# Weighted values of two attention steps multiplied together, at the end of every second step

## Chip, core and metric

One core of one Trainium2 chip runs the whole program. The metric is the device time of one execution in microseconds (us), as the median of several. TensorE (PE) multiplies, VectorE (DVE), ScalarE (ACT) and GpSimd (POOL) do the elementwise work, and the queue of SyncE (SP) issues the DMAs.

## What is computed

Two layers, each of the form x + layer(group norm of x), on x of shape (16, 384, 32, 32), all in fp32. The first is attention with 12 heads of 32 channels over 1024 positions, the second a clustering layer. Cut to what matters here:

```python
# layer 0, for each of 16 samples, N = 1024 positions, 12 heads of 32 channels
attn = softmax(einsum('bhnd,bhmd->bhnm', q, k) * SCALE, axis=-1)
out  = einsum('bhnm,bhmd->bhnd', attn, v)          # the weighted values
x    = x + proj(out)
# layer 1: f, v = 1x1 convolutions of the normed x; similarity of each position to 16
# centres of its fold, one best centre kept, values averaged by centre and given back
x    = x + conv(clustered(v))
```

## The kernel before

The four engines and the DMA queue each run a program of their own, tied by semaphores. The work is cut into **windows**: window w does the attention of sample w, and in between the projection and the whole second layer of sample w-1, and the normalisation and first products of sample w+1. The first window has no sample behind it, a last short one (`tail`) no attention. The 14 windows in the middle are a loop of 7 turns with two windows each.

A window has 48 **steps** S (`SPAN`): 3 groups of 4 heads, for each group 2 halves of 512 query positions, for each half 8 blocks of 128 key positions. Step S of PE is written out in `window` of the tensor block: two score products `scores(S, 0)` and `scores(S, 1)` (line 660, fp32r, 512 columns), one filler item, `scores(S, 2)`, a filler, `scores(S, 3)`, a filler, `weighted_values(S)` (line 675), and all other fillers of the step. The tables at the top of the file (`DEN_AT`, `QK_AT`, `NUM_AT` and so on) say which filler stands in which step. In most steps the first three fillers are products whose row maximum is wanted (`max`, line 456), then comes one other item, then a fourth `max`, then the rest.

- The scores go to three PSUM banks in turn. ACT reads each in `weights(S, h)` (line 827, exp) and writes `prob`, a ring of three steps. PE may write a score bank when the exp three scores back is done.
- `weighted_values(S)` multiplies the `prob` of step T = S-1 with the values of that key block: 4 fp32 matmuls of 128 rows by 32 columns, one a head, each into its own 32 partitions of the bank `obank`, added up over the 8 key blocks. An fp32 matmul shows as two matmul records in the trace, so the four are 8 records. It waits for the exps of step T, and for `o_copied` where a new half begins. Its last matmul raises `pv_done`.
- ACT waits on `pv_done` in `weights` (the `prob` ring) and in `heads_out` (steps 0, 8, 16, ..., line 836), which copies the finished `obank` out.
- POOL adds the `prob` of each step to `psums` (line 1222, two instructions of 128x1024 a step, none where S % 8 is 0). The exp of step S waits for the sum of step S-3.
- The filler `den` (steps 1, 9, 17, 25, 33, 41) multiplies `psums` with ones (line 566, again 4 fp32 matmuls of 32 columns); POOL's first sum of the new half waits for it. The filler `nm` (steps 5, 13, 21, 29, 37, 45) is a transpose to 16 columns of output (line 484).
- Fillers use four PSUM banks in turn (`RING`); an item waits until DVE or ACT has read the item four places before. DVE reduces each `max` product (line 911) and does its own small chains in between: `channel_moments` (lines 891 to 896) in steps 9 and 15, the group scale (lines 902 to 906), reciprocals (line 1100), the similarity of the second layer.

Of the kernel before, what the change touches and what calls it, by code (L numbers as in the profile page):

```python
# [8 lines left out]
P = 128  # L9
# [3 lines left out]
GROUPS, HPG = 3, 4  # L13
# [3 lines left out]
STEPS = 16  # L17
SPAN = GROUPS * STEPS
# [206 lines left out]
def conv_kernel(nc, x, qkv_t, proj_t, proj_b, wf_t, bf, wv_t, bv, wp_t, bp, alpha, beta, consts, y):  # L225
# [3 lines left out]
    with ctx:  # L229
        def sb(name, shape, dt=f32):  # L230
            return ctx.enter_context(nc.sbuf_tensor(name, shape, dt))

        def sem(name):
            return ctx.enter_context(nc.semaphore(name))
# [28 lines left out]
        vt0 = sb("vt0", [P, 8, C])  # L263
        prob = sb("prob", [P, 6, N])
# [38 lines left out]
        score, work, obank = bank[0:3], bank[3:7], bank[7]  # L303
# [8 lines left out]
        exp_done = sem("exp_done")  # L312
        pv_done = sem("pv_done")
        sum_done = sem("sum_done")
        o_copied = sem("o_copied")
# [3 lines left out]
        freed_act = sem("freed_act")  # L319
# [130 lines left out]
        def _(pe):  # L450
            mm = nc.tensor.matmul
# [21 lines left out]
            def group_stats(out):  # L473
                for k in range(KC):
                    last = mm(out[64:96, 0:2], grp_avg[:, k, :], mv[:, k, :], start=(k == 0), stop=(k == KC - 1))
                return last
# [11 lines left out]
            for i, (kind, a) in enumerate(PRE_WORK):  # L488
# [7 lines left out]
                if kind == "bT":  # L496
                    for k in range(KC):
                        last = nc.tensor.transpose(out[:, k * P:k * P + P], agg[:, k * P:k * P + P], ident)
                elif kind == "bw":
                    pe.wait_ge(freed_act, 1)  # L500
                    for k in range(KC):
                        last = mm(out[:, 0:C], aggt[:, k, :], wp[:, k, :], start=(k == 0), stop=(k == KC - 1))
                elif kind == "gs1":
                    pe.wait_ge(mv0_ready, 1)
                    last = group_stats(out)
                elif kind == "gs2":
                    pe.wait_ge(gb0_ready, 1)
                    last = group_back(out)
                elif kind == "qk":
                    pe.wait_ge(xn_ready, KC)  # L510
                    last = qk_chunk(a // 4, a % 4, out)
                elif kind == "v8":
                    last = value_tile(a, 0, C, out)
                elif kind == "max":
# [3 lines left out]
                    last = max_tile(a, 0, int(half), out)  # L518
                else:
                    pe.wait_ge(negmax, 1)  # L520
                    last = max_rows(out)
                last.then_inc(work_ready, 1)

            def window(win):
# [136 lines left out]
                       qs[0:KROWS, (2 * g + half) % 3, h, :], start=True, stop=True).then_inc(score_ready, 1)  # L661

                def weighted_values(S):
                    T = (S - 1) % SPAN
                    tg, tkb = T // STEPS, T % 8
                    if tkb == 0:
                        pe.wait_ge(o_copied, win.count(6, T // 8))
                    if T == 0:
                        pe.wait_ge(freed_act, win.total(1, 0))
                    if T == 2 * STEPS and win.second:  # L670
                        pe.wait_ge(freed_act, win.freed(win.number(("vb", 7)))[1])
                    pe.wait_ge(exp_done, win.count(192, 4 * S))
                    for h in range(HPG):
                        r = slice(32 * h, 32 * h + 32)
                        last = mm(obank[r, :], vt0[:, tkb, tg * P + 32 * h:tg * P + 32 * h + 32],  # L675
                                  prob[:, (2 * T + h // 2) % 6, (h % 2) * 512:(h % 2) * 512 + 512],
                                  start=(tkb == 0), stop=(tkb == 7))
                    last.then_inc(pv_done, 1)

                for S in range(SPAN):  # L680
                    items = WORK[win.kind][S]
                    if win.attends:
                        scores(S, 0)
                        scores(S, 1)
                    for kind, a in items[0:1]:
                        fill(S, kind, a)
                    if win.attends:
                        scores(S, 2)
                    for kind, a in items[1:2]:
                        fill(S, kind, a)  # L690
                    if win.attends:
                        scores(S, 3)
                    for kind, a in items[2:3]:
                        fill(S, kind, a)
                    if S > 0 and win.attends or S == 0 and win.second:
                        weighted_values(S)
                    for kind, a in items[3:]:
                        fill(S, kind, a)
# [10 lines left out]
        def _(act):  # L709
# [24 lines left out]
            def window(win):  # L734
# [87 lines left out]
                def weights(S, h):  # L822
                    R = S - 3
                    act.wait_ge(score_ready, win.count(192, 4 * S + h + 1))
                    act.wait_ge(pv_done, win.count(48, S - 2))
                    act.wait_ge(sum_done, win.count(84, sums(R + 1 if R % 8 == 0 else R, h // 2)))
                    nc.scalar.activation(prob[:, (2 * S + h // 2) % 6, (h % 2) * 512:(h % 2) * 512 + 512],  # L827
                                         score[(4 * S + h) % 3][:, :], ACT.Exp, scale=SCALE0).then_inc(exp_done, 1)

                def heads_out(S):  # L830
                    H = (S // 8 - 1) % 6
                    half = H % 2
                    act.wait_ge(pv_done, win.count(48, S))
                    if S and win.second:
                        act.wait_ge(work_ready, win.ready(win.number(("proj", 3 * half + 2))))
                    nc.scalar.activation(ao[:, H // 2, half * 512:half * 512 + 512], obank[:, :], ACT.Copy).then_inc(o_copied, 1)
# [446 lines left out]
```

## Time and profile before

| | us |
|---|---|
| runs | 5331.45, 5323.18, 5323.16 |
| median | 5323.18 |
| the profiled execution's own time | 5331.53 |
| its span, first to last instruction | 5329.7 |
| PE busy | 5004.7 (94%) |
| PE weight loads | 2681.4 (50%) |
| DVE busy | 3451.1 (65%) |
| ACT busy | 2384.5 (45%) |
| POOL busy | 3497.8 (66%) |
| mean granted clock of PE | 0.96 |

Busy time of PE is the time covered by modelled matmuls, and matmuls overlap, so a gap of some hundred ns between two starts does not show as idle time. The DMA engines are busy 18% of the time. The granted clock is 1 where the engine runs at 2.4 GHz and 0.5 where it runs at 1.2 GHz.

### The profile page before, as it was taken

How to read it: one execution, taken by the hardware profiler on the slowest of the kernel's cores; microseconds unless marked ns; L12 is line 12 of the kernel's file. 1: busy time of each engine (PE TensorE's matmuls, PEld its weight loads, DVE VectorE, ACT ScalarE, POOL GpSimd, SP SyncE). 2: the span in 40 equal slices, each digit the busy share in tenths (PEclk: the TensorE clock that was granted, in tenths of full speed). 3: DMA queues.
4: the chain of work that ended last, by engine and by line, in shares of the span. 5: the costliest groups of instructions: out<-in, count | busy, mean ns of one | idle time of the engine just before them, and what ended most of it. 6: DMA issues, size and time to landing. Idle time of an engine off the chain costs nothing.

```text
span 5329.7 us, 84030 instructions
## 1 busy us (share of the span) xinstructions
PE 5004.7 (94%) x22265; PEld 2681.4 (50%) x22265; DVE 3451.1 (65%) x5863; ACT 2384.5 (45%) x4855; POOL 3497.8 (66%) x1556
## 2 busy tenths in 40 slices
PE   7899999999999999999999999999999999999987
PEld 3345545455454554545545455454555545555445
DVE  4766676666766667666666666766666576666753
ACT  2544444444444444444444444444444444444442
POOL 1886676666666666666767666666666676666671
PEclk8999999999999999999999999999999999999998
DMA  3221221212112121122111212112121211212100
GB/s 95 58 53 41 56 51 29 63 37 66 45 31 61 33 70 41 31 61 49 54 47 25 70 42 57 42 37 66 33 62 37 59 48 30 65 33 66 31 25 12
DMA packets 118530, 254.86 MB, mean 48 GB/s; under 512 B 35200, under 2 KB 39936, under 8 KB 118016
## 3 DMA queue, kind: packets, MB, share of 16 engines
q1 hardware_dynamic: 118016, 248.88, 18.0%
q8 instruction: 216, 3.54, 0.3%
q14 instruction: 298, 2.44, 0.1%
HBM read 71.01 MB, written 25.17 MB: 18 GB/s over the span
## 4 chain that ended last, share of the span: by engine, by line
PE 77%; DVE 9%; issue 7%; ACT 3%; SPq 1%; POOL 1%; DMA 1%; ACTq 0%; DVEq 0%; POOLq 0%
PE bank L675 13%; PE bank L660 12%; PE bank L456 11%; PE bank L463 9%; PE bank L469 5%; PE bank L588 5%; PE bank L610 4%; PE bank L616 4%; DVE mx L911 3%; PE bank L647 2%; PE bank L635 2%; PE bank L566 2%; ACT prob L827 2%; PE bank L629 1%; PE bank L651 1%
## 5 line engine op out<-in xcount | busy, mean ns | idle before, releaser
L1222 POOL TENSOR_TENSOR psums<-psums,prob 128x1024 f32<-128x1024 f32 x1152 | 2699.2, 2366 | 664.3 <-ACT prob L827 656.2
L911 DVE TENSOR_REDUCE mx<-bank 128x1 f32<-128x512 f32 x3072 | 1997.4, 677 | 812.8 <-PE bank L456 760.4
L827 ACT ACTIVATE prob<-bank 128x512 f32<-128x512 f32 x3072 | 1618.6, 605 | 733.7 <-PE bank L660 690.6
L456 PE MATMUL bank<-ks,qs 96*128 96x512 f32 x3072 | 1410.4, 461 | 74.9 <-DVE mx L911 67.7
L660 PE MATMUL bank<-qs,ks 98*128 98x512 f32 x3072 | 1310.4, 467 | 119.0 <-ACT prob L827 111.0
L1222 POOL TENSOR_TENSOR psums<-prob 128x1024 f32<-128x1024 f32 x192 | 453.7, 2383 | 998.8 <-PE bank L566 918.5
L675 PE MATMUL bank<-prob,vt 128*32 128x512 f32 x6144 | 873.2, 642 | 0.0
L660 PEld LDWEIGHTS bank<-qs,ks 98*128 98x128 f32 x3072 | 577.6, 193 | 568.1 <-ACT prob L827 377.0
L456 PEld LDWEIGHTS bank<-ks,qs 96*128 96x128 f32 x3072 | 601.1, 196 | 387.3 <-DVE mx L911 173.6
L463 PE MATMUL bank<-xn,wqkv 128*128 128x512 f32 x1152 | 550.3, 615 | 13.7 <-DVE mx L911 9.7
L463 PEld LDWEIGHTS bank<-xn,wqkv 128*128 128x128 f32 x1152 | 214.3, 195 | 327.0 <-issue 260.7
L1100 DVE RECIPROCAL rden<-rden 128x128 f32<-128x128 f32 x384 | 360.3, 939 | 18.4 <-ACT rden L765 17.5
L616 PE MATMUL bank<-xn,wf 128*128 128x256 f32 x1152 | 309.0, 418 | 14.1 <-DVE mx L911 11.7
L469 PE MATMUL bank<-wqkv,xn 128*128 128x256 f32 (+2 forms) x1488 | 316.0, 350 | 4.0 <-DVE qst L924 3.5
L469 PEld LDWEIGHTS bank<-wqkv,xn 128*128 128x128 f32 x1488 | 234.6, 194 | 158.0 <-DVE mx L911 88.6
L616 PEld LDWEIGHTS bank<-xn,wf 128*128 128x128 f32 x1152 | 232.5, 209 | 122.6 <-issue 62.4
L610 PE MATMUL bank<-wv,xn 128*128 128x384 f32 x768 | 275.4, 496 | 0.0
L675 PEld LDWEIGHTS bank<-prob,vt 128*32 128x32 f32 x6144 | 123.9, 110 | 294.0 <-ACT prob L827 244.4
L588 PE MATMUL bank<-ao,wproj 128*128 128x512 f32 x576 | 268.5, 603 | 0.1
L782 ACT ACTIVATE sqt<-bank,cols 128x256 f32<-128x256 f32 x192 | 91.0, 474 | 352.4 <-PE bank L616 352.4
L1206 POOL TENSOR_TENSOR rn<-nsq,cst 128x16 f32<-128x16 f32 x64 | 185.8, 2903 | 49.4 <-DVE nsq L1040 49.4
L924 DVE TENSOR_TENSOR qst<-bank,qst 128x512 fp32r<-128x512 f32 x96 | 66.4, 692 | 225.2 <-ACT qst L758 203.9
(117 smaller groups left out, 3910.5 us busy)
## 6 DMA issues: line engine op xcount, KB each, us to landing
ks<-kst SPq DMA_DIRECT2D x576, 128.0 KB, 2.3
qs<-qst SPq DMA_DIRECT2D x1152, 64.0 KB, 2.0
xc<-x SPq DMA_DIRECT2D x75, 512.0 KB, 3.6
xr<-x SPq DMA_DIRECT2D x51, 512.0 KB, 4.5
y<-xr SPq DMA_DIRECT2D x48, 512.0 KB, 3.5
qs<-nmp SPq DMA_DIRECT2D x192, 8.0 KB, 1.8
wqkv<-qkv_t SPq DMA_DIRECT2D x1, 1728.0 KB, 10.1
cst<-consts SPq DMA_DIRECT2D x1, 604.5 KB, 6.3
```

The costliest lines, as they stand in the source:

```text
L456: return mm(out, qs[0:96, half_buf, h, qt * P:qt * P + P], ks[0:96, buf, h, kh * 512:kh * 512 + 512], start=True, stop=True)
L463: last = mm(out[:, :], wqkv[:, k, w0 + g * P:w0 + g * P + P], xn[:, k, n0:n0 + 512], start=(k == 0), stop=(k == KC - 1))
L469: last = mm(out[:, 0:c1 - c0], xn[:, k, t * P:t * P + P], wqkv[:, k, 2 * C + c0:2 * C + c1], start=(k == 0), stop=(k == KC - 1))
L588: last = mm(out[:, :], wproj[:, k, oc * P:oc * P + P], ao[:, k, half * 512:half * 512 + 512], start=(k == 0), stop=(k == KC - 1))
L610: last = mm(out[:, 0:C], xn1[:, k, hf * P:hf * P + P], wv[:, k, :], start=(k == 0), stop=(k == KC - 1))
L616: last = mm(out[:, e * QT:e * QT + QT], wf[:, k, d * P:d * P + P], xn1[:, k, :], start=(k == 0), stop=(k == KC - 1))
L660: mm(score[(4 * S + h) % 3][:, :], ks[0:KROWS, win.ks(g), h, kb * P:kb * P + P], qs[0:KROWS, (2 * g + half) % 3, h, :], start=True, stop=T ...
L675: last = mm(obank[r, :], vt0[:, tkb, tg * P + 32 * h:tg * P + 32 * h + 32], prob[:, (2 * T + h // 2) % 6, (h % 2) * 512:(h % 2) * 512 + 51 ...
L827: nc.scalar.activation(prob[:, (2 * S + h // 2) % 6, (h % 2) * 512:(h % 2) * 512 + 512], score[(4 * S + h) % 3][:, :], ACT.Exp, scale=SCAL ...
L911: return v.tensor_reduce(mx[:, half, i, m % 2:m % 2 + 1], out[:, :], AX.X, ALU.max)
L1100: ins = v.reciprocal(r, r)
L1222: nc.gpsimd.tensor_tensor(psums[:, p, :], so_far, prob[:, (2 * S + p) % 6, :], ALU.add).then_inc(sum_done, 1)
```

## The change

`weighted_values` is called only in even steps, and then does two steps of `prob`, T = S-2 and T = S-1, one after the other: 8 fp32 matmuls of 32 columns (16 records) without anything between them. In step 0 these are steps 46 and 47 of the window before. `pv_done` goes up once for a pair, so 24 times in a window, and ACT's two waits count in pairs.

```diff
                 def weighted_values(S):
-                    T = (S - 1) % SPAN
-                    tg, tkb = T // STEPS, T % 8
...
-                    pe.wait_ge(exp_done, win.count(192, 4 * S))
-                    for h in range(HPG):
...
+                    for T in ((S - 2) % SPAN, (S - 1) % SPAN):
+                        tg, tkb = T // STEPS, T % 8
+                        if tkb == 0:
+                            pe.wait_ge(o_copied, win.count(6, T // 8))
...
+                        if T % 2 == 0:
+                            pe.wait_ge(exp_done, win.count(192, 4 * S))
+                        for h in range(HPG):
+                            r = slice(32 * h, 32 * h + 32)
+                            last = mm(obank[r, :], vt0[:, tkb, tg * P + 32 * h:tg * P + 32 * h + 32],
+                                      prob[:, (2 * T + h // 2) % 6, (h % 2) * 512:(h % 2) * 512 + 512],
+                                      start=(tkb == 0), stop=(tkb == 7))
                     last.then_inc(pv_done, 1)
...
-                    if S > 0 and win.attends or S == 0 and win.second:
+                    if S % 2 == 0 and (S > 0 and win.attends or S == 0 and win.second):
                         weighted_values(S)
...
-                    act.wait_ge(pv_done, win.count(48, S - 2))
+                    act.wait_ge(pv_done, win.count(24, (S - 1) // 2))
...
-                    act.wait_ge(pv_done, win.count(48, S))
+                    act.wait_ge(pv_done, win.count(24, S // 2))
```

How the order on PE moves, at two places of the first window (the pattern is the same in all). Line 675 of before is line 677 of the changed kernel. First the end of step 10 (even) and step 11 (odd), before:

```order
L456 MATMUL bank<-ks,qs 128x512
L675 MATMUL bank<-prob,vt 32x512 x4
L463 MATMUL bank<-xn,wqkv 128x512 x3
L456 MATMUL bank<-ks,qs 128x512
L660 MATMUL bank<-qs,ks 128x512 x2
L456 MATMUL bank<-ks,qs 128x512
L660 MATMUL bank<-qs,ks 128x512
L456 MATMUL bank<-ks,qs 128x512
L660 MATMUL bank<-qs,ks 128x512
L456 MATMUL bank<-ks,qs 128x512
L675 MATMUL bank<-prob,vt 32x512 x4
L456 MATMUL bank<-ks,qs 128x512
```

The same place on PE in the changed kernel:

```order
L456 MATMUL bank<-ks,qs 128x512
L677 MATMUL bank<-prob,vt 32x512 x8
L463 MATMUL bank<-xn,wqkv 128x512 x3
L456 MATMUL bank<-ks,qs 128x512
L660 MATMUL bank<-qs,ks 128x512 x2
L456 MATMUL bank<-ks,qs 128x512
L660 MATMUL bank<-qs,ks 128x512
L456 MATMUL bank<-ks,qs 128x512
L660 MATMUL bank<-qs,ks 128x512
L456 MATMUL bank<-ks,qs 128x512 x2
L660 MATMUL bank<-qs,ks 128x512 x2
```

Step 10 now holds eight matmuls of weighted values, and step 11 goes from its third maximum straight to its fourth. The second place is step 9 on PE, where `den` (line 566) follows the weighted values before:

```order
L456 MATMUL bank<-ks,qs 128x512
L675 MATMUL bank<-prob,vt 32x512 x4
L566 MATMUL bank<-psums,cst 32x512 x4
L456 MATMUL bank<-ks,qs 128x512
L660 MATMUL bank<-qs,ks 128x512 x2
```

and step 9 on PE in the changed kernel:

```order
L660 MATMUL bank<-qs,ks 128x512
L456 MATMUL bank<-ks,qs 128x512
L566 MATMUL bank<-psums,cst 32x512 x4
L456 MATMUL bank<-ks,qs 128x512
L660 MATMUL bank<-qs,ks 128x512 x2
```

Here `den` stands alone between two products of full width, and it is issued earlier in the step by one set of weighted values. On DVE, POOL and the DMA queue the order of the instructions stays as it was.

## Rows read from the trace of the kernel before

**Rows 1.** The page, busy time: busy us, share of span, instructions.

```profile
PE 5004.7 (94%) x22265; PEld 2681.4 (50%) x22265; DVE 3451.1 (65%) x5863; ACT 2384.5 (45%) x4855; POOL 3497.8 (66%) x1556
```

**Rows 2.** Waits of PE, longest two: us in total, times, longest us.

```profile
PE bank L660 <- ACT prob L827: 111.0, 153, 5.0
PE bank L456 <- DVE mx L911: 67.7, 68, 5.6
```

**Rows 3.** Groups of instructions: busy us, mean ns of one, idle before.

```profile
L675 PE MATMUL bank<-prob,vt 128*32 128x512 f32 x6144 | 873.2, 642 | 0.0
```

**Rows 4.** Timeline, one set of weighted values: start us, us, engine, line, instruction.

```profile
2005.49 0.40 PE L456 MATMUL bank<-ks,qs 96*128 96x512 f32 x1
2005.82 1.06 PE L675 MATMUL bank<-prob,vt 128*32 128x512 f32 x8
2006.81 2.84 PE L588 MATMUL bank<-ao,wproj 128*128 128x512 f32 x6
...
2007.78 0.19 PEld L588 LDWEIGHTS bank<-ao,wproj 128*128 128x128 f32 x1 [0.24 <-issue]
2008.21 0.19 PEld L588 LDWEIGHTS bank<-ao,wproj 128*128 128x128 f32 x1 [0.24 <-issue]
...
2009.73 0.63 PE L660 MATMUL bank<-qs,ks 98*128 98x512 f32 x2
2010.20 0.40 PE L456 MATMUL bank<-ks,qs 96*128 96x512 f32 x1
```

**Rows 5.** Timeline, weighted values followed by the transpose of an nm item.

```profile
1999.48 1.06 PE L675 MATMUL bank<-prob,vt 128*32 128x512 f32 x8
...
2000.48 0.28 PE L484 MATMUL bank<-cst,nmx 128*16 128x128 f32 x1
```

**Rows 6.** Timeline, step 9 of the sixth window, PE, DVE and POOL.

```profile
1698.36 1.07 PE L675 MATMUL bank<-prob,vt 128*32 128x512 f32 x8
...
1699.24 1.04 PE L566 MATMUL bank<-psums,cst 128*32 128x512 f32 x8
...
1699.62 0.16 DVE L895 TENSOR_TENSOR msq<-mv 128x3 f32<-128x3 f32 x1
1699.81 0.16 DVE L896 TENSOR_TENSOR mv<-mv,msq 128x3 f32<-128x3 f32 x1
...
1700.21 0.50 PE L456 MATMUL bank<-ks,qs 96*128 96x512 f32 x1
1700.39 2.35 POOL L1222 TENSOR_TENSOR psums<-prob 128x1024 f32<-128x1024 f32 x1 [9.75 <-PE bank L566]
```

**Rows 7.** Timeline, steps 10 and 11 of the same window, DVE and PE.

```profile
1704.28 0.83 DVE L902 SCALAR_TENSOR_TENSOR gst<-gst 32x1 f32<-32x1 f32 x1
...
1713.74 0.50 PE L456 MATMUL bank<-ks,qs 96*128 96x512 f32 x1 [0.60 <-DVE mx L911]
...
1715.14 0.82 PE L480 MATMUL bank<-gst,cst 32*128 32x2 f32 x6 [0.90 <-DVE mx L911]
```

**Rows 8.** Timeline, steps 15 and 16 of the same window, POOL, DVE and PE.

```profile
1740.97 4.67 POOL L1222 TENSOR_TENSOR psums<-psums,prob 128x1024 f32<-128x1024 f32 x2 [1.14 <-ACT prob L827]
...
1741.94 1.43 DVE L895 TENSOR_TENSOR msq<-mv 128x3 f32<-128x3 f32 x1
...
1743.40 2.27 DVE L896 TENSOR_TENSOR mv<-mv,msq 128x3 f32<-128x3 f32 x1
...
1746.32 0.50 PE L456 MATMUL bank<-ks,qs 96*128 96x512 f32 x1 [2.87 <-DVE mx L911]
```

**Rows 9.** Stretches: length, busy us PE, PEld, DVE, ACT, POOL, clock, DMA share, GB/s.

```profile
104.60:335.20 230.60, 208.47 (x939) 102.19 (x938) 161.16 (x260) 118.77 (x228) 201.91 (x90) 0.95 0.24 60
1702.70:1715.90 13.20, 11.41 (x55) 5.74 (x52) 12.82 (x21) 5.06 (x10) 12.29 (x7) 1.00 0.13 40
1746.30:1757.00 10.70, 9.93 (x45) 5.35 (x49) 5.95 (x11) 5.31 (x11) 1.64 (x1) 0.84 0.51 113
1785.00:1795.00 10.00, 7.92 (x35) 4.42 (x33) 9.46 (x11) 6.57 (x14) 8.43 (x4) 1.00 0.19 57
```

More of the change, by code:

```diff
@@ L663, in weighted_values @@
                 def weighted_values(S):
-                    T = (S - 1) % SPAN
-                    tg, tkb = T // STEPS, T % 8
[L666 to L671, printed above, removed]
-                    pe.wait_ge(exp_done, win.count(192, 4 * S))
-                    for h in range(HPG):
[L674 to L677, printed above, removed]
+                    for T in ((S - 2) % SPAN, (S - 1) % SPAN):
+                        tg, tkb = T // STEPS, T % 8
+                        if tkb == 0:
+                            pe.wait_ge(o_copied, win.count(6, T // 8))
+                        if T == 0:
+                            pe.wait_ge(freed_act, win.total(1, 0))
+                        if T == 2 * STEPS and win.second:
+                            pe.wait_ge(freed_act, win.freed(win.number(("vb", 7)))[1])
+                        if T % 2 == 0:
[5 more added lines that the diff above has]
+                                      start=(tkb == 0), stop=(tkb == 7))
                     last.then_inc(pv_done, 1)
```

## The prediction

> **What bounds the kernel now.** I read the busy times first: PE is busy 94% of the span, POOL 66%, DVE 65%, ACT 45% [rows 1]. Then the waits of PE: 111.0 us for exps of ACT and 67.7 us for reductions of DVE [rows 2], in places that come again in every window. So PE sets the time nearly everywhere, and other engines at a few places. The weighted values themselves never wait (0.0 idle before them in 6144 records) [rows 3]. What is left is what a set of them costs beside its own streaming; for that I read starts, not ends, in the timeline of one set [rows 4].
>
> An fp32 pass of 512 columns takes 0.43 us: two weight loads of line 588 are that far apart (2007.78 and 2008.21). An fp32r product takes 0.235 us: two of them from 2009.73 to 2010.20. From the start of the maximum product ahead of the set (2005.49) to that of the second score product behind the projection (the pair at 2009.73) lie 4.24 us. In them stand two fp32r products (0.47; the one at 2009.73 is the end point), six passes of the projection (2.57) and, as the four heads run side by side, two passes of weighted values (0.86). That is 3.90, so **about 0.33 us are lost in going into the narrow set and out of it**: 0.33 less 0.235, so 0.10, on the way in (2005.49 to 2005.82), 0.13 from 2005.82 to 2006.81 beside 0.86, and 0.10 more before the projection runs evenly. A set thus holds PE for 0.86 + 0.33 = 1.19 us.
>
> **The change, part by part.** *Joining two sets.* Where `den` follows a set, the two narrow groups start 0.88 us apart (1698.36 to 1699.24), almost the bare 0.86 [rows 6]. A second set of the same shape can thus follow the first at 0.88 or less: eight matmuls take 2 x 0.86 + 0.33 = 2.05 us in place of 2.38, 0.33 saved for a pair. There are 24 pairs in a window, of three kinds. In 6 the odd step has `den`: it used to share way in and way out with the set ahead of it and now pays its own, so the pair saves almost nothing; I take 0.01 (0.88 less 0.86, halved). In 6 the odd step has the transpose of `nm`, with 16 columns. From set to transpose the start-to-start time is 1.00 us, as if to a wide product, not 0.88 as to `den` [rows 5]. Alone between wide products it may pay nothing or the 0.33; between 0 and 0.33 saved I take 0.22, nearer the upper end since the row looks like the one to a wide product. The other 12 save 0.33. A window: 12 x 0.33 + 6 x 0.22 + 6 x 0.01 = 5.3 us.
>
> The Trainium skill, TensorEngine Tiling (Array Packing), section on the key properties of tiling modes, says that a change of tiling mode drains the engine while another tile of the same mode does not. By that rule a transpose of 16 columns that counts as a narrow tile pays way in and out by itself, the six `nm` pairs save nothing, and a window gives 4.0 instead of 5.3; the sum below would end 20 us higher, near 5303. The trace here speaks half against that, by the 1.00 us.
>
> *Moving the sets.* The set of odd steps (T even) moves one step later: an odd step gets 1.19 us shorter on PE, the even step behind it longer by 0.86. Where PE is the bound at both, only the sum counts. Where something else holds PE between the end of an odd step and the set of the next even step, and that something began before the removed set, the 1.19 us turn into waiting and the 0.86 are still to be paid. Three such places:
>
> - Step 16. DVE's two tiny instructions of `channel_moments` in step 15 take 1.43 and 2.27 us and end with POOL's two sums (1740.97 plus 4.67 is 1745.64), and PE waits 2.87 us for DVE behind them [rows 8]. POOL's start hangs on an exp of step 15, ahead of the removed set. Lost: 1.2 us.
> - Steps 10 and 11. DVE is busy 12.82 of 13.20 us [rows 9], and PE waits 0.60 and 0.90 us for it at the end of step 11 [rows 7]. Lost again 1.2. Against that stands a gain: `den` in step 9 comes earlier, at most by 0.88, and by about half of that since its buffer is freed by a reduction that ends near 1698.7; POOL's sums start that much sooner, and line 902 of DVE, which takes 0.83 us and ends with POOL's pair (1700.39 plus two times 2.35 is 1705.09), ends sooner by 0.45. Lost: 0.75.
> - Steps 20 to 23. DVE has 9.46 and ACT 6.57 of 10.00 us busy and PE only 7.92 [rows 9]; the saving of about one and a half pairs, 0.5 us, goes into waiting.
>
> I add 0.2 for short odd steps elsewhere in which ACT cannot finish its exps. Together 2.65 us a window. The long stall of step 0 (up to 5.0 us in [rows 2], in windows that open a turn of the loop) I cost at nothing: ACT's last item of step 47 stands behind the removed set, so it moves earlier with PE.
>
> *The waits.* `pv_done` in `weights` costs nothing: for odd S it now asks for the set at the end of step S-1, and PE issues that set ahead of the scores which the same exp needs anyway. If that order were not there, every exp of an odd step would come up to a set later. `heads_out` waits for a longer set in steps 8, 16, ..., but is followed by a step without `o_copied` being asked for, since the new half begins two steps later. DMAs are neither added nor passed.
>
> *The first window.* It takes 230.60 us for 48 steps, 4.8 a step, with POOL busy 201.91 [rows 9]; two sums of 2.35 are 4.7. POOL sets it and I give it no gain. 15 windows are left.
>
> **The sum.** 15 x (5.3 - 2.65) = 40 us. The profiled execution took 5331.5, which gives 5291.5; it lies 8.3 us above the median of the runs, 5323.2, and against that the forecast is **5283 us**.
>
> **The rivals.**
> - *All of it is kept.* DVE, POOL and ACT do not hold PE at those places, or move with it: 15 x 5.3 = 80 us, 5243. For it: PE is 94% busy. Against: the 67.7 us of waits for DVE [rows 2].
> - *More clock loss.* After the stall of step 16 the granted clock is 0.84 of full over 10.7 us [rows 9], so some of it ran at 1.2 and the rest at 2.4 GHz; that is 1.7 us of work lost. Longer stalls at steps 12 and 16 could bring one more such stretch a window: 15 x 1.7 = 26 us back, 5309. Against: both places have low clock already.
> - *Absorbed.* Odd steps become short enough that POOL (4.7 us of sums a step) or DVE sets more of them; then within 10 us of before, about 5320. For it: DVE and POOL are at 65%. Against: a pair of steps averages 13 us and the sums of a pair need 9.4.
> - *DVE caught behind POOL in step 9: slower.* Lines 895 and 896 run in 0.16 us each there, at 1699.62 and 1699.81, since POOL starts only at 1700.39, behind `den` [rows 6]. In step 15 the same two take 1.43 and 2.27 with POOL at work [rows 8]. If the earlier `den` lets POOL start before 1699.62 (that needs 0.77 us of the 0.88), both wait for its sums, until 1704.2 in place of 1699.97: 4.2 us on DVE, which is full from there to step 12. 15 x 4.2 = 63 us against the 40: 5346. Against: the buffer of `den` is freed near 1698.7, so it can gain only about 0.45 and POOL starts near 1699.95, just behind line 896. The point from which it decides is thus some 0.15 us away. The Trainium skill, SBUF — State Buffer, in the part on the two sides of SBUF, gives the reason as a rule: VectorE and GpSimd share a pair of ports that one instruction holds alone to its end, also for VectorE instructions with two SBUF inputs. The durations in step 15 agree with that.
> - *The change doesn't join them.* If the second set pays the way in and out again, nothing is saved and the losses stay: 15 x 2.45 = 37 us slower, 5360. The 0.88 us to `den` speak against it.
>
> **How the numbers follow.** My forecast (a gain between 15 and 65 us) 0.50, all kept 0.12, more clock loss 0.13, absorbed 0.11, caught behind POOL 0.12, not joined 0.02. A measurement of this kernel can tell about 0.2%, 10.6 us. Faster: 0.50 + 0.12 + 0.13 = 0.75; same 0.11; slower 0.14. The range takes in the full gain with the upper price of the `nm` pairs (15 x 6.0 would be 90, so 85 with a little kept back: 5238) and above reaches past "absorbed" to 5334, 11 us over the median; outside are the two slower cases.
>
> **What the profile after would show.** The set of weighted values as one group of 16 records of about 1.9 us, next start 2.0 us behind its first. `den` directly behind a maximum product. The wait of PE for DVE at step 16 about 4 us in place of 2.87; lines 895 and 896 in step 9 still 0.16 each. Mean granted clock 0.95 to 0.96. Wrong would be: 895 or 896 in step 9 above 1 us; a gap of over 1 us between the two sets; waits of PE for ACT well above 111 us.

## The result, and the profile after

The changed kernel takes 5367.12 us in the median of 4 runs (5359.99 to 5370.27), the kernel before 5323.17 (4 runs): a ratio of 1.0079, 95% interval 1.0062 to 1.0097. It is 44 us **slower**, where 40 us faster had been forecast. The profiled execution of after is the fastest of its four and that of before the slowest of its own, so the two spans, 5358.2 and 5329.7, are only 28.5 us apart.

The page after, busy times, to be read beside [rows 1]:

```profile
PE 4945.4 (92%) x22265; PEld 2744.1 (51%) x22265; DVE 3431.4 (64%) x5863; ACT 2379.0 (44%) x4855; POOL 3502.7 (65%) x1556
```

PE is busy 59 us less and the span is longer: PE saved work and waits more. The waits of PE after (us in total, times, longest), beside [rows 2]:

```profile
PE bank L456 <- DVE mx L913: 95.4, 91, 5.2
PE bank L660 <- ACT prob L829: 80.3, 126, 2.6
PE bank L660 <- issue: 44.5, 6, 8.1
PE bank L463 <- DVE mx L913: 24.2, 21, 1.8
...
PE bank L588 <- DVE mx L913: 13.6, 15, 0.9
```

Waits for DVE have grown: 95.4 after 67.7 in front of the maxima, 24.2 and 13.6 in front of two fillers that had 9.7 and none before. Waits for ACT have shrunk (80.3 after 111.0); that isn't the work of the joined sets in general, since a version below with all of them but the one of step 0 shows 105.9. The joined set in the timeline (start us, us, engine, line, instruction):

```profile
1976.37 0.39 PE L456 MATMUL bank<-ks,qs 96*128 96x512 f32 x1
1976.69 1.92 PE L677 MATMUL bank<-prob,vt 128*32 128x512 f32 x16
1978.55 0.38 PE L469 MATMUL bank<-wqkv,xn 128*128 128x128 f32 x1
```

From the start of the joined set to the next matmul lie 1.86 us, in place of twice 0.99 [rows 4]. The joining itself works as forecast.

What decides is where steps got shorter. The following table comes from the starts of the first score product of each step, averaged over the 14 windows of the loop: the change of an odd step, of the even step behind it, and of both, in us, after less before.

```
odd, even step    odd    even    both  |  odd, even step    odd    even    both
 1, 2           -0.92    0.86   -0.07  |  25, 26          -1.11    0.74   -0.37
 3, 4           -0.00    0.72    0.72  |  27, 28          -1.19    0.12   -1.07
 5, 6           -0.01    0.52    0.51  |  29, 30          -0.01    0.86    0.84
 7, 8           -0.53    0.80    0.28  |  31, 32          -1.14    0.86   -0.28
 9, 10          -0.01    1.37    1.37  |  33, 34          -0.90    0.71   -0.19
11, 12           0.05    1.21    1.26  |  35, 36          -1.19    0.86   -0.33
13, 14           0.00    0.79    0.79  |  37, 38          -1.20    0.85   -0.35
15, 16          -0.81    1.09    0.28  |  39, 40          -1.18    0.93   -0.26
17, 18          -0.87    1.16    0.29  |  41, 42          -0.89    0.85   -0.04
19, 20          -1.64    0.89   -0.75  |  43, 44          -1.18    0.86   -0.32
21, 22          -1.18    1.81    0.63  |  45, 46          -0.00    0.80    0.79
23, 24          -3.87    0.86   -3.01  |  47, 0            1.66   -0.79    0.88
```

Two groups stand out. From step 31 to 44 the forecast nearly comes true: most odd steps are 1.14 to 1.20 us shorter, those with `den` 0.9, and the even ones about 0.86 longer, so that a plain pair gives 0.26 to 0.33. But steps 3, 5, 9, 11, 13, 29 and 45 did not get shorter at all though a whole set left them, while the even steps behind pay for it. The pairs 3 to 14, 29 and 30, 45 and 46 cost 6.6 us a window together; steps 19 to 26 give back 3.5.

The clock has a part in both. The granted clock, taken step by step and averaged over the same 14 windows, says for how long PE ran at 1.2 GHz: in steps 10 to 12 for 4.9 us a window before and 9.0 after, in steps 23, 25 and 37 for 7.6 before and 2.0 after. At half speed half of that time is lost work. So some 2.1 of the 2.6 us that the pairs 9 to 12 cost are clock, and some 2.8 us a window came back in steps 23, 25 and 37 (estimates from those clocks).

**Step 5 of the seventh window**, first after (it starts at 2003.70), on PE, DVE and ACT; in brackets stands the idle time ahead of an instruction and what ended it:

```profile
2003.66 0.60 ACT L760 ACTIVATE qst<-bank 128x512 fp32r<-128x512 f32 x1 [3.98 <-PE bank L463]
...
2004.29 0.69 DVE L926 TENSOR_TENSOR qst<-bank,qst 128x512 fp32r<-128x512 f32 x1 [3.64 <-ACT qst L760]
...
2004.90 0.68 DVE L913 TENSOR_REDUCE mx<-bank 128x1 f32<-128x512 f32 x1
...
2005.62 0.19 DVE L916 TENSOR_REDUCE nmx<-mx 128x16 f32<-128x32 f32 x1
2005.72 1.88 DVE L913 TENSOR_REDUCE mx<-bank 128x1 f32<-128x512 f32 x3
2005.86 0.09 PEld L484 LDWEIGHTS bank<-cst,nmx 128*16 128x16 f32 x1 [0.62 <-DVE nmx L916]
...
2006.46 0.50 PE L456 MATMUL bank<-ks,qs 96*128 96x512 f32 x1 [0.32 <-DVE mx L913]
2007.05 0.30 PEld L588 LDWEIGHTS bank<-ao,wproj 128*128 128x128 f32 x2 [0.41 <-DVE mx L913]
```

and the same step before (it starts at 1997.59):

```profile
1997.55 0.60 ACT L758 ACTIVATE qst<-bank 128x512 fp32r<-128x512 f32 x1 [3.13 <-PE bank L463]
...
1998.18 0.69 DVE L924 TENSOR_TENSOR qst<-bank,qst 128x512 fp32r<-128x512 f32 x1 [2.93 <-ACT qst L758]
...
1998.79 0.68 DVE L911 TENSOR_REDUCE mx<-bank 128x1 f32<-128x512 f32 x1
...
1999.51 0.19 DVE L914 TENSOR_REDUCE nmx<-mx 128x16 f32<-128x32 f32 x1
1999.61 1.88 DVE L911 TENSOR_REDUCE mx<-bank 128x1 f32<-128x512 f32 x3
...
2000.95 0.30 PEld L588 LDWEIGHTS bank<-ao,wproj 128*128 128x128 f32 x2 [0.27 <-DVE mx L911]
2000.95 2.84 PE L588 MATMUL bank<-ao,wproj 128*128 128x512 f32 x6
```

The four banks of the fillers are the tie. The projection (line 588) is written into the bank of the second maximum of the step, and DVE can read that only after the low part of q of step 4, the last maximum of step 4 and the first of step 5. It starts 3.36 us after the step's first product before (2000.95 less 1997.59) and 3.35 after (2007.05 less 2003.70). **DVE's reads paced this step in both kernels.** Before, the set of weighted values lay in that time; after, PE stands in front of the same reads.

DVE isn't short of time here. It stood idle for 2.93 us before the low part of q (3.64 after), until ACT had copied the product of line 463, which PE makes at the end of step 4. The chain thus starts with PE's own product at the end of the even step, goes over ACT's copy and DVE's queue of reads, and comes back to PE 3.4 us into the odd step. What PE does in between, with the set or without it, doesn't change its length. That is how an engine that is 65% busy can hold one that is 94% busy. Over the whole kernel before, DVE stands 203.9 us in this one wait:

```profile
DVE qst L924 <- ACT qst L758: 203.9, 92, 6.0
```

The view had said it, in the row of the weight load, whose idle time before ended with "DVE mx" at 2000.95. The matmul of the same instant shows no idle time, since the modelled end of the maximum product ahead of it reaches over the wait. In step 3 the two paths are within 0.1 us of each other before (the projection starts 4.30 us after the step's first product and 4.22 us in the changed kernel, where it waits for DVE), so a removed set gives nothing there either.

### The profile page after: what moved, and what is told of

It reads as the page before. It is cut to its first block, busy times and chain, and to the rows that moved or that the text cites. A ratio compares the mean times of both kernels' runs of the same rounds, so it can differ in the third digit from the quotient of the medians.

```text
span 5358.2 us, 83946 instructions
## 1 busy us (share of the span) xinstructions
PE 4945.4 (92%) x22265; PEld 2744.1 (51%) x22265; DVE 3431.4 (64%) x5863; ACT 2379.0 (44%) x4855; POOL 3502.7 (65%) x1556
## 3 DMA queue, kind: packets, MB, share of 16 engines
q8 instruction: 222, 3.64, 0.3%
## 4 chain that ended last, share of the span: by engine, by line
PE 77%; DVE 10%; issue 7%; ACT 3%; SPq 1%; POOL 1%; DMA 1%; DVEq 0%; ACTq 0%; POOLq 0%
PE bank L677 13%; PE bank L660 12%; PE bank L456 11%; PE bank L463 9%; PE bank L588 5%; PE bank L610 5%; DVE mx L913 5%; PE bank L469 4%; PE bank L616 4%; PE bank L647 2%; PE bank L635 2%; PE bank L629 2%; PE bank L566 2%; PE bank L622 1%; PE bank L651 1%
## 5 line engine op out<-in xcount | busy, mean ns | idle before, releaser
L456 PE MATMUL bank<-ks,qs 96*128 96x512 f32 x3072 | 1409.7, 463 | 99.2 <-DVE mx L913 95.4
L660 PE MATMUL bank<-qs,ks 98*128 98x512 f32 x3072 | 1329.4, 473 | 126.7 <-ACT prob L829 80.3
L660 PEld LDWEIGHTS bank<-qs,ks 98*128 98x128 f32 x3072 | 588.6, 197 | 568.2 <-ACT prob L829 330.6
L677 PE MATMUL bank<-prob,vt 128*32 128x512 f32 x6144 | 785.7, 631 | 1.0 <-ACT prob L829 1.0
L463 PE MATMUL bank<-xn,wqkv 128*128 128x512 f32 x1152 | 540.7, 606 | 28.2 <-DVE mx L913 24.2
L677 PEld LDWEIGHTS bank<-prob,vt 128*32 128x32 f32 x6144 | 166.8, 114 | 412.0 <-issue 311.3
L616 PE MATMUL bank<-xn,wf 128*128 128x256 f32 x1152 | 284.8, 394 | 8.7 <-DVE mx L913 6.3
L588 PE MATMUL bank<-ao,wproj 128*128 128x512 f32 x576 | 271.5, 609 | 15.4 <-DVE mx L913 13.6
L616 PEld LDWEIGHTS bank<-xn,wf 128*128 128x128 f32 x1152 | 220.1, 195 | 75.9 <-issue 32.1
L925 DVE TENSOR_TENSOR kst<-bank,kst 128x512 fp32r<-128x512 f32 x96 | 66.3, 691 | 228.0 <-ACT kst L760 211.6
```

What stands on the lines that cost most here:

```text
L456: return mm(out, qs[0:96, half_buf, h, qt * P:qt * P + P], ks[0:96, buf, h, kh * 512:kh * 512 + 512], start=True, stop=True)
L463: last = mm(out[:, :], wqkv[:, k, w0 + g * P:w0 + g * P + P], xn[:, k, n0:n0 + 512], start=(k == 0), stop=(k == KC - 1))
L588: last = mm(out[:, :], wproj[:, k, oc * P:oc * P + P], ao[:, k, half * 512:half * 512 + 512], start=(k == 0), stop=(k == KC - 1))
L616: last = mm(out[:, e * QT:e * QT + QT], wf[:, k, d * P:d * P + P], xn1[:, k, :], start=(k == 0), stop=(k == KC - 1))
L660: mm(score[(4 * S + h) % 3][:, :], ks[0:KROWS, win.ks(g), h, kb * P:kb * P + P], qs[0:KROWS, (2 * g + half) % 3, h, :], start=True, stop=T ...
```

## The experiments

Two theories of the loss. **A**: the loss sits in single odd steps that the reads of the filler banks pace, so that a set taken out of them saves nothing and costs 0.86 us in the even step behind. **B**: the change costs a little everywhere, by larger bursts or a lower clock. A theory **C** asks what part the seam between two windows has (steps 47 and 0, +0.88 in the table). All times below are medians; ratios are to the kernel before in the same runs. Where single places are joined, the edit is this, with `JOIN` the set of even S in which two steps are multiplied together; `pv_done` then counts single steps again, as before:

```diff
-                def weighted_values(S):
-                    T = (S - 1) % SPAN
+                def weighted_values(S, T):
...
-                    pe.wait_ge(exp_done, win.count(192, 4 * S))
+                    if not (S in JOIN and T % 2):
+                        pe.wait_ge(exp_done, win.count(192, 4 * S))
...
-                    if S > 0 and win.attends or S == 0 and win.second:
-                        weighted_values(S)
+                    if (S > 0 and win.attends or S == 0 and win.second) and (S + 1) % SPAN not in JOIN:
+                        if S in JOIN:
+                            weighted_values(S, (S - 2) % SPAN)
+                        weighted_values(S, (S - 1) % SPAN)
```

### Joined only where nothing was lost

```diff
+JOIN = {2, 16, 18, 20, 22, 24, 26, 28, 32, 34, 36, 38, 40, 42, 44}
```

> Two steps are joined only at S = 2, 16 to 28 (even) and 32 to 44 (even); at all other places one set per step as before. Theory A (buffers): the loss of the change comes from single odd steps, 3, 5, 7, 9, 11, 13, 29 and 45, in which the fourth filler now reaches its wait for DVE's read of the last item of the step before, because the set that stood there is gone. Then the places joined here give what their steps gave in the changed kernel, summed over the pairs -5.8 us a window (3.0 of it in steps 23 and 24, where clock may play in), 14 windows: about 82 us faster than before, 5241, and between 5235 and 5265. Theory B (the change costs everywhere a little: lower clock, larger bursts): some of the loss stays, 5323 to 5345.

Measured: 5247.08 us (5244.94 to 5249.76), ratio 0.9851 (0.9834 to 0.9867), 79 us faster than the 5326.16 of before in the same runs. Steps 3 to 10, 29, 30, 45 and 46 are within 0.02 us of before, the pairs from 31 to 44 within 0.13 us of the changed kernel. That is theory A's number (5241, between 5235 and 5265); B, 5323 to 5345, is out. Not each of the 15 places pays: the pairs 1 and 2, 15 and 16, 17 and 18 and 21 and 22 are 0.15, 0.88, 0.17 and 0.63 us longer than before here too.

### The complement

```diff
+JOIN = {4, 6, 8, 10, 12, 14, 30, 46}
```

> The complement: joined only at S = 4, 6, 8, 10, 12, 14, 30 and 46. Theory A: these pairs cost 0.72, 0.51, 0.28, 1.37, 1.26, 0.79, 0.84 and 0.79 us in the changed kernel, 6.6 a window, 14 windows: 92 us slower than before, 5415 (5390 to 5420), far more than the change itself. Theory B: less than the change, 5323 to 5345.

Measured: 5442.49 us, ratio 1.0217 (1.0198 to 1.0237), 116 us slower, far more than the change itself. It is also more than A's 92 and above A's range, 5390 to 5420: the joined pairs cost 7.3 us a window and not 6.6, and step 23, where nothing is joined, is 1.14 us longer, with 2 us more of it at the low clock. Steps 3, 5, 9, 11, 13, 29 and 45 change by 0.11 us at most although a set left each, and steps 4, 6, 8, 14, 30 and 46 grow by 0.86 to 0.88. Joining is not good or bad of itself: the change is, nearly, the sum of a third of the places that costs and of the rest that together pays (116 less 79 is 37 of the 44; the seam is next).

### The seam of the windows left apart

```diff
+JOIN = set(range(2, 48, 2))
```

> All even steps joined but S = 0: step 46 is multiplied at the end of step 47 and step 47 at the end of step 0, as before. In the changed kernel steps 47 and 0 together are 0.88 us longer a window, since PE itself stands still for 8 us at the loop's end. Theory C (the joined set at the window's seam changes where the engines wait at the loop's end): 14 x 0.88, so 12 us come back, 5355. If that stop lies where code is fetched and has nothing to do with the set: 5362 to 5370, and the stop of some 8 us is still there.

Measured: 5365.52 us (5361.67 to 5373.96), 1.0078 (1.0061 to 1.0095), no difference to the changed kernel. Steps 47 and 0 are back to their length of before and the wait of 8.1 us on PE's own issue is gone, as theory C had it. The two steps give 0.91 us a window back, 13 us in all. But a window is still 1.68 us over before (1.59 in the changed kernel), since steps 4, 6, 14 and 46 are now 0.15, 0.36, 0.07 and 0.07 us longer than in it and others moved too.

The complement, whose seam was never touched, has the same lengths in steps 4 and 6 (7.07 and 7.37 us to 0.01; 6.92 and 7.01 in the changed kernel). So this difference doesn't come from the seam but with the `JOIN` edit, and what that edit changes beside the places is the count of `pv_done` that ACT waits for. In step 6 ACT's first exp starts 1.27 us after the step's first product here, in the complement and in the kernel before, and 0.91 us after it in the changed kernel. Why a count by pairs lets it start earlier stays open. The seam thus costs some 13 us, the changed kernel's way of counting gives back some 10, so the two nearly cancel: with the 37 us of the two parts above they make 40 of the 44. C explains part of the loss, and this test by itself couldn't show it.

### The fourth maximum ahead of the other fillers in even steps

```diff
-        steps.append(head + others[:1] + rest + others[1:])
+        if S % 2 == 0:
+            steps.append(head + rest + others)
+        else:
+            steps.append(head + others[:1] + rest + others[1:])
```

> The changed kernel, with the fourth maximum ahead of the other fillers in even steps (head, fourth maximum, others) in place of behind the first of them. Theory A: in the odd step behind, the fourth filler then waits for an item that DVE reads without a reduction of 0.63 us queued ahead of it; seven steps (5, 7, 9, 11, 13, 29, 45) get up to 0.63 us back each, 4 us a window, some 50 us: 5315 (5300 to 5335), and the waits for DVE in steps 5, 7, 9, 13 and 45 shrink. Theory B: no change, 5360 to 5370.

Measured: 5308.97 us (5307.77 to 5314.72), ratio 0.9966 (0.9954 to 0.9979): 58 us faster than the changed kernel and a little faster than before. The pairs 3 to 14 went from 4.9 to 1.3 us of loss a window, and steps 15 to 18 lost 1.5 of that again. The bank on which the odd step waits is read one reduction (0.68 us) sooner.

Which step got shorter needs care. By the starts of the first score products the gain seems to lie in the even steps (0.4 us each). But with the maximum moved away, the first score product of the next step stands right behind an fp32 product, and its start shows earlier: it lies 0.63 us ahead of the second one and not 0.24. From second score product to second score product, step 4 is unchanged and steps 5, 7, 9, 11, 13 and 45 are 0.58, 0.35, 0.40, 1.28, 0.59 and 0.58 us shorter than in the changed kernel; step 29, behind a step in which nothing moved, is unchanged. That is 3.8 us a window where A said 4, in the odd steps, with all sets still joined.

### Half the DVE work of a maximum, in both kernels

Half of each maximum is left out, so the results of these two kernels are wrong.

```diff
-                return v.tensor_reduce(mx[:, half, i, m % 2:m % 2 + 1], out[:, :], AX.X, ALU.max)
+                return v.tensor_reduce(mx[:, half, i, m % 2:m % 2 + 1], out[:, 0:256], AX.X, ALU.max)
```

> The changed kernel with every maximum taken over 256 of the 512 columns, so that DVE's reduction is about 0.27 us shorter (line 913, 3072 times). It leaves out half of each maximum. To be read against e8, the kernel before with the same edit. Theory A (in the odd steps DVE's reading of the filler banks sets the pace, in both kernels, so a set removed there gives nothing): with DVE faster those steps get shorter by what the set took, and the joined kernel is now faster than the other, by 50 to 130 us (24 pairs with 0.33 saved in 18 of them, 80 us a run, and the gain of steps 19 to 24, 40 us more). Theory B (joined sets cost of themselves): e7 is 30 to 45 us slower than e8, as with full reductions.

> The kernel before with the maxima taken over 256 of 512 columns (half of each maximum is left out), the partner of e7. Theory A: faster than before too, since steps 3, 5, 9, 13, 29 and 45 are paced by DVE in it already, by some 20 to 60 us: 5265 to 5305. Theory B (PE is the bound in those steps): within 10 us of before.

Measured: 5192.56 us (5186.7 to 5198.72) joined and 5262.25 (5256.47 to 5267.63) apart, in the same runs: joined is now **70 us faster**, where with full reductions it is 44 slower. The group of the reductions, in the joined kernel and then in the other (busy us, mean ns of one, idle before):

```profile
L913 DVE TENSOR_REDUCE mx<-bank 128x1 f32<-128x256 f32 x3072 | 1224.8, 413 | 1037.1 <-PE bank L456 976.0 <-DVE bdc L1048 3.1 <-PE bank L484 0.7
```

```profile
L911 DVE TENSOR_REDUCE mx<-bank 128x1 f32<-128x256 f32 x3072 | 1225.7, 413 | 1124.6 <-PE bank L456 1056.2 <-issue 13.8 <-DVE bdc L1046 3.1
```

A reduction takes 413 ns in place of 677. Taking out the set now shortens steps 3, 5, 7, 13 and 45 by 0.53 to 1.08 us and steps 11 and 29 by 1.3 and 1.4 (they gave 0.00 with full reductions, step 7 0.53); only step 9 still gives nothing; what holds it was not tried (DVE's pooling of 1.2 us an instruction stands there). And the kernel with sets apart got 68 us faster by DVE work alone (5330.35 before in these runs), more than the 60 I had set as the most, although PE shows 94% busy in the kernel before. Not all of it came from where I had said: steps 5, 13 and 45 gave 0.21 each, 29 gave 0.59 and 3 nothing, while steps 9 to 11 gave 1.0 together, 16 gave 1.07 and 37, by its clock, 0.70.

This is the sharpest of the tests: the same change turns its sign with the time of a DVE instruction. The eight pairs that cost 6.6 us a window with full reductions cost 0.3 with halved ones.

### Only steps 20, 22 and 24 joined

```diff
+JOIN = {20, 22, 24}
```

> The kernel before with sets joined at S = 20, 22 and 24 only. In the changed kernel steps 19 to 24 are 3.1 us a window shorter together, nearly all of it in step 23, where PE waited for ACT and then ran at low clock. If putting the set of step 21 into step 22 does that by itself (work laid over a wait, no low clock behind it): 14 x 3.1, 44 us faster, 5280 (5270 to 5295). If it only came with the shifts of the steps ahead: 14 x 0.33 x 2, 5315 to 5325.

Measured: 5285.3 us (5262.3 to 5287.91), ratio 0.9905 (0.9874 to 0.9937), 45 us faster, from three places. Steps 22 and 23 of the seventh window on PE before:

```profile
2114.25 1.07 PE L675 MATMUL bank<-prob,vt 128*32 128x512 f32 x8
...
2118.18 0.40 PE L660 MATMUL bank<-qs,ks 98*128 98x512 f32 x1
2119.20 0.50 PE L660 MATMUL bank<-qs,ks 98*128 98x512 f32 x1 [0.61 <-ACT prob L827]
...
2120.38 0.50 PE L660 MATMUL bank<-qs,ks 98*128 98x512 f32 x1 [0.45 <-ACT prob L827]
...
2122.33 0.52 PE L660 MATMUL bank<-qs,ks 98*128 98x512 f32 x1 [1.21 <-ACT prob L827]
...
2123.21 1.94 PE L675 MATMUL bank<-prob,vt 128*32 128x512 f32 x8
2125.07 2.05 PE L616 MATMUL bank<-xn,wf 128*128 128x256 f32 x6
```

and with the three places joined:

```profile
2093.28 1.92 PE L676 MATMUL bank<-prob,vt 128*32 128x512 f32 x16
...
2098.06 0.63 PE L661 MATMUL bank<-qs,ks 98*128 98x512 f32 x2
...
2099.00 0.50 PE L661 MATMUL bank<-qs,ks 98*128 98x512 f32 x1
...
2100.95 0.50 PE L661 MATMUL bank<-qs,ks 98*128 98x512 f32 x1 [1.22 <-ACT prob L830]
...
2101.52 1.46 PE L617 MATMUL bank<-xn,wf 128*128 128x256 f32 x6
```

The second set, laid in step 22, covers the first two waits of step 23. They aren't all gained: the waits of steps 22 and 23 together go from 2.5 to 2.1 us a window, since one of them comes up in step 22 instead, which is 1.80 us longer and not 0.86. The stretch of step 23 in the table by windows (length, busy times, then the granted clock), before and with the three places joined:

```profile
2118.20:2129.40 11.20, 8.93 (x30) 3.95 (x28) 6.53 (x13) 6.37 (x14) 7.70 (x4) 0.85 0.00 0
```

```profile
2098.10:2105.20 7.10, 5.81 (x20) 3.40 (x19) 5.17 (x10) 5.09 (x12) 6.06 (x3) 1.00 0.00 0
```

and the three slow microseconds of it before:

```profile
2123.00:2126.00 3.00, 3.00 (x11) 1.04 (x11) 1.19 (x3) 0.73 (x2) 3.00 (x3) 0.50 0.00 0
```

Before, PE stood three times within 4 us and then ran at 1.2 GHz for over 3 us (a set of 8 records took 1.94 us in place of 1.07); with one wait left it ran at 2.4 GHz throughout. Step 23 is 4.0 us shorter, of which 1.19 are the set that left it and 0.85 are waits; most of the remaining 2 us is clock.

### Both ideas together, and two trimmed versions

```diff
+JOIN = {2, 6, 8, 16, 18, 20, 22, 24, 26, 28, 32, 34, 36, 38, 40, 42, 44}
...
+        if S in (2, 4, 6, 8, 10, 12, 14, 44):
+            steps.append(head + rest + others)
```

> The joined places of e1 and S = 6 and 8 besides, with the fourth maximum put ahead of the other fillers in steps 2 to 14 (even) and 44. In e4 against before the pairs 5 and 6, 7 and 8, and 43 and 44 changed by -0.08, -0.09 and -0.72 us (e1: 0, 0 and -0.32), and where no set is moved the earlier reads can only shorten steps 3 to 14. Theory A: 0.6 us a window and more, so 5 to 40 us faster than e1: 5207 to 5242. If the order of the fillers does nothing by itself: 5247.

Measured: 5260.58 us (5257.57 to 5262.25), 0.9870 (0.9849 to 0.9891), against 0.9851 of the first version: no faster than it, and outside the 5207 to 5242 that A was to give. Against the first version, and by second score products, steps 9 and 10 are 0.51 us shorter, but steps 5 to 8 with their two joined sets are 0.25 longer, steps 11 and 12 1.09 and step 25 0.39. What I had expected of steps 43 and 44 (-0.72 for -0.32) was only the shown start of a product, as above: with step 45 they give 0.12.

```diff
+JOIN = {20, 22, 24, 26, 28, 32, 34, 36, 38, 40, 42, 44}
```

> e1 without the joined sets at S = 2, 16 and 18, so joined at S = 20 to 28 and 32 to 44 (even). In e1 against before the pairs of steps 1 and 2, 15 and 16, 17 and 18 were 0.15, 0.88 and 0.17 us longer a window; the 0.88 is the set laid behind the wait of step 16. If step times add up place by place: 14 x 1.2, 17 us faster than e1: 5230 (5220 to 5240). If not: 5247 or more.

Measured: 5248.91 us (5243.18 to 5253.47), 0.9862 (0.9840 to 0.9885), no better than the first version and outside the 5220 to 5240 expected. Steps 15 to 18 became 1.09 us shorter, as expected, steps 1 and 2 no shorter, and steps 19, 12 and 23 took 0.6, 0.2 and 0.2 back.

```diff
+        if S in (4, 44):
+            steps.append(head + rest + others)
```

> e10 with the fourth maximum ahead of the other fillers in steps 4 and 44 alone. In e6 against e1 steps 3 to 5 were 0.59 and steps 43 and 44 0.41 us shorter with it. If that adds up: 14 x 1.0, 14 us faster than e10: 5216 (5208 to 5225); if the later steps take it back, as steps 11 and 12 did in e6, the same as e10.

Measured: 5250.86 us (5240.09 to 5254.79), 0.9865 (0.9842 to 0.9888), the same as the one above. The order of the fillers gave 0.11 us at step 5 and 0.10 at step 45, by second score products, and not 0.59 and 0.41; step 25 took 0.39 back. Place-by-place sums hold where PE alone paces the steps; between waits they fail. The first version stays the one with the lowest median, 1.5% faster than the kernel before, but these last three can't be told apart from it by their intervals.

## Why the prediction was wrong

**What it costs to go in and out.** Right for the sets: 1.86 us for a joined set up to the next start (the terms 2 x 0.86 + 0.13 give 1.85, though 2.0 was written), and the pairs of steps 35 and 36, 39 and 40, 43 and 44 at -0.33, -0.26 and -0.32. The `den` pairs 1 and 2, 41 and 42 gave 0.07 and 0.04 (0.01 said); in the other four of that kind waits or clock are mixed in.

For the transpose of `nm` no pair of the changed kernel gives a clean price. The pair 37 and 38 shows -0.35, but in 7 of the 14 windows before step 37 ran in part at 1.2 GHz, and the row of such a window and of one at full clock are

```profile
913.67:920.35 6.68, 6.68 (x28) 3.40 (x28) 3.41 (x7) 2.66 (x5) 5.46 (x4) 0.74 0.01 2
2224.18:2229.49 5.31, 5.31 (x29) 2.90 (x28) 3.22 (x7) 2.56 (x5) 4.09 (x3) 1.00 0.01 3
```

In the changed kernel the step takes 4.66 us, so against full clock it gave only 0.65 of the 1.19, and the pair cost 0.2. DVE holds this step too:

```profile
2229.96 0.31 PEld L643 LDWEIGHTS bank<-cst,two 128*128 128x128 f32 x3 [0.24 <-DVE mx L913]
...
2230.56 1.59 PEld L610 LDWEIGHTS bank<-wv,xn 128*128 128x128 f32 x6 [0.29 <-DVE mx L913]
```

With halved reductions these waits are gone from the first part of the step. From the third maximum to the transposes of line 643 lie 1.67 us with the set (first pair of rows) and 0.57 without it (second pair):

```profile
2177.50 0.40 PE L456 MATMUL bank<-ks,qs 96*128 96x512 f32 x1
...
2179.17 0.49 PE L643 MATMUL bank<-cst,two 128*128 128x128 f32 x3
```

```profile
2155.73 0.39 PE L456 MATMUL bank<-ks,qs 96*128 96x512 f32 x1
...
2156.30 0.49 PE L643 MATMUL bank<-cst,two 128*128 128x128 f32 x3
```

So the set took 1.10 us here, and moving it for 0.86 saves 0.24: the 0.22 was about right, though it was a choice between 0 and 0.33 and not worked out. The rule of the Trainium skill (TensorEngine Tiling (Array Packing), key properties), with the 16-column transpose read as a narrow tile, would have given 0; the trace lies nearer to the 0.33 of a transpose that pays nothing, and agrees with the rule for `den` and the sets.

**The step that failed** is "Where PE is the bound at both, only the sum counts", followed by a list of three places and 0.2 us for all others. Eight odd steps were missing, 3, 5, 7, 9, 11, 13, 29 and 45 (11 was priced, for another reason). They are paced by DVE's reads of the filler banks (7 in part), and where one is, up to 0.86 us are lost and not 0.33 won. Steps 21 and 37 are held by 0.3 and 0.5 us besides. In the changed kernel the pairs from 3 to 14 with 29, 30, 45 and 46 cost 6.6 us a window, 92 us over 14 windows (some 29 of them by the clock in steps 10 to 12), where by my terms they would have given about 14 us: four of the eight are `nm` pairs and one has `den`, so 3 x 0.33 + 4 x 0.22 + 0.01 = 1.9, less the 0.75 priced at step 11 and part of the 0.2 for short steps, makes 1.0 a window. I had read the zero idle time of matmuls and the 65% of DVE, where the idle time of the weight loads beside them ended with DVE. The measured 5367 us lie near the 5360 of the rival in which the sets aren't joined, but that is chance: they are joined, and the loss has another cause.

**Steps 15 and 16.** The mechanism was right: PE's wait there is 3.68 us in place of 2.87 [rows 8], as the row of after shows, and the first version has step 15 shorter by 0.81 and step 16 longer by 1.69, so 0.88 for the pair, as 1.2 less 0.33 says. In the changed kernel itself the pair costs only 0.28; why it is less there was not tried.

```profile
2078.95 0.80 PE L456 MATMUL bank<-ks,qs 96*128 96x512 f32 x1 [3.68 <-DVE mx L913]
```

**Steps 20 to 23**: the sign was wrong. I gave 0.5 us away; steps 19 to 24 gave 3.1 back, 44 us in all. Some 0.9 of that are three pairs by my own terms and 0.4 waits for ACT that the moved set lay over; the most part is the low clock behind the waits of step 23, which went away. The pair 27 and 28 (-1.07) shows an added set that costs next to nothing because a wait stood there: step 28 is 0.12 us longer and not 0.86, and the wait of PE before is gone after.

```profile
2162.99 2.85 PE L616 MATMUL bank<-xn,wf 128*128 128x256 f32 x12 [0.47 <-DVE mx L911]
```

I had priced only sets that leave in front of a wait, not sets that arrive in front of one.

**Step 9 and POOL's ports.** The rival did not occur, though by less than I said: lines 897 and 898 (895 and 896 before) take 0.16 and 0.17 us, and POOL starts just behind them.

```profile
2032.09 0.16 DVE L897 TENSOR_TENSOR msq<-mv 128x3 f32<-128x3 f32 x1
2032.29 0.17 DVE L898 TENSOR_TENSOR mv<-mv,msq 128x3 f32<-128x3 f32 x1
...
2032.49 2.35 POOL L1224 TENSOR_TENSOR psums<-prob 128x1024 f32<-128x1024 f32 x1 [9.63 <-PE bank L566]
```

`den` came 0.40 us earlier in the step (0.45 said), for the reason given, its bank being freed late; it now waits 0.50 us there. In step 15 line 897 takes 1.43 us again, with POOL at work, and ends within 0.02 us of POOL's instruction. The rule of the Trainium skill on the shared pair of ports (SBUF — State Buffer, the two sides of SBUF) agrees with that; no run here tries it by itself.

**Clock.** 0.957 after 0.960 over the whole span: 8.6% in place of 8.0% of the time at 1.2 GHz, some 35 us more, half of which is lost work. Over the whole span the rival had the right sign and its size was 17 us and not 26. At the places that it named it was as large as it said: steps 10 to 12 and 16 ran 4.6 us a window longer at 1.2 GHz, which is 2.3 us of lost work, 32 us in all. Steps 23, 25 and 37 gave 2.8 us a window back and hid it. The first version has 0.969.

**The first window** gave nothing, as said (0.7 us shorter). The profiled span grew by 22 us in the loop's 14 windows and 8 in the last window with attention; the rest up to the 44 us of the medians is that the two profiled executions are the fast end of one and the slow end of the other.

## What to carry to other kernels

An engine at 94% is not the bound in every step: before a piece of work is moved out of a step, ask for each single step which buffer its next instruction waits for and who reads it, and take that from the idle time of weight loads, since a matmul's modelled end hides waits of a few hundred ns. Then follow the reader back: where it stood idle itself until a product of the step before was there, a faster step only waits longer. Work that leaves such a stretch saves nothing, and work that arrives ahead of a wait can cost next to nothing, so a change that does both everywhere should be applied place by place; here the same edit was worth -79 us in 15 of 24 places and +116 us in 8 others. And where steps are compared by the start of one product, check that the product ahead of it is of the same kind in both kernels.

## What was not expected of the hardware

- Before the clock fell in step 23, PE had stopped for 0.61, 0.45 and 1.21 us in short order; with one stop of 1.22 us the stretch stayed at 2.4 GHz. Moving the first two out of the step took nearly 3 us out of it beside the set, of which only 0.4 us are waits saved over steps 22 and 23 together.
- PE itself stood still for up to 8.1 us in 6 turns of the loop, waiting for nothing that the profile shows, when its program was the joined one. With only the set at the seam moved back that wait is gone, and the run no faster. What PE waits for there stays open.
- A score product's start shows 0.4 us earlier behind an fp32 product than behind a maximum product: the next product starts 0.63 us after it and not 0.24.
